# Multiplying the merge of two graph convolutions in plain float32, with rows as the result

## The diff under test

The third layer leaves its result in plain float32 only (`hbuf`). The merge takes 128 columns of `hbuf` as the stationary operand and the merge matrix `wm`, loaded unsplit, as the moving one, so its result has nodes as partitions. The bias `bmrow`, spread over all partitions once, is added to the residual by GpSimd ahead of time. The table of the last chain is one turn shorter.

```diff
-LAST_CHAIN = {0: ["h0"], 1: ["layer1"], 2: ["layer2"], 3: ["layer3"], 4: ["merge"], 5: ["rows"],
-              6: ["norm_a", "norm_b"], 7: ["normT"], 8: ["gates"], 9: ["top_a"], 10: ["top_b"],
-              11: ["rank", "close"]}
+LAST_CHAIN = {0: ["h0"], 1: ["layer1"], 2: ["layer2"], 3: ["layer3"], 4: ["merge", "rows"],
+              5: ["norm_a", "norm_b"], 6: ["normT"], 7: ["gates"], 8: ["top_a"], 9: ["top_b"],
+              10: ["rank", "close"]}
...
+            sp.dma_start(wm[:, :, :], wsm[:, 2 * LAYERS * D:].rearrange("p (i d) -> p i d", i=2)).then_inc(wm_in, 16)
             load_x(1)
...
+            def residual(j):
+                pool.wait_ge(xres_in, 16 * j + 16)
+                pool.wait_ge(bm_row, 1)
+                nc.gpsimd.tensor_tensor(rows(xres[:, :]), rows(xres[:, :]),
+                                        bmrow[:, :].rearrange("p (o d) -> p o d", o=1).to_broadcast([P, JT, D]), ALU.add)\
+                    .then_inc(rows_plus, 1)
...
             for j in range(CLOSED + 1):
+                residual(j)
                 make_rows(j)
                 scatter(j)
...
+            residual(BLOCKS - 1)
...
                 elif name == "merge":
-                    for half in range(2):
-                        pe.wait_ge(h_split, 8 * j + 6 + half + 1)
-                        at = slice((2 * LAYERS + half) * D, (2 * LAYERS + half + 1) * D)
-                        last = three(lay[0][:, :], Wsh[:, at], Wsl[:, at], lh[:, half, :], ll[:, half, :],
-                                     half == 0, half == 1)
-                    last.then_inc(merge_psum, 1)
-                elif name == "rows":
-                    pe.wait_ge(merge_sb, j + 1)
-                    turn_rows(lay[1], [hbuf[:, 0, t * P:t * P + P] for t in range(JT)]).then_inc(merge_rows, 1)
+                    pe.wait_ge(h_last, 2 * j + 2)
+                    for t in range(JT):
+                        for half in range(2):
+                            last = pe.matmul(lay[1][:, t * P:t * P + P], hbuf[:, half, t * P:t * P + P], wm[:, half, :],
+                                             start=half == 0, stop=half == 1)
+                    last.then_inc(merge_rows, 1)
...
                 if isinstance(b, int) and b == 1:
                     pe.wait_ge(w_lo, 1)
                     pe.wait_ge(small_split, 3)
+                    pe.wait_ge(wm_in, 16)
+                    pe.wait_ge(bm_spread, 1)
+                    pe.matmul(lay[0][:, 0:D], ones[:, :], bmrow[:, :], start=True, stop=True).then_inc(bm_psum, 1)
...
-                        nc.scalar.activation(hbuf[:, half, :], lay[half][:, :], ACT.Relu, bias=bias)
-                        nc.scalar.activation(lh[:, half, :], lay[half][:, :], ACT.Relu, bias=bias)\
-                            .then_inc(h_hi, 1)
-                elif name == "merge":
-                    act.wait_ge(merge_psum, j + 1)
-                    nc.scalar.activation(hbuf[:, 0, :], lay[0][:, :], ACT.Identity,
-                                         bias=smallS[:, C_BM:C_BM + 1]).then_inc(merge_sb, 1)
+                        plain = nc.scalar.activation(hbuf[:, half, :], lay[half][:, :], ACT.Relu, bias=bias)
+                        if l == LAYERS:
+                            plain.then_inc(h_last, 1)
+                        else:
+                            nc.scalar.activation(lh[:, half, :], lay[half][:, :], ACT.Relu, bias=bias)\
+                                .then_inc(h_hi, 1)
...
-                    for half in range(2):
-                        dve.wait_ge(h_hi, 8 * j + 2 * l + half + 1)
+                    for half in range(2 if l < LAYERS else 0):
+                        dve.wait_ge(h_hi, 6 * j + 2 * l + half + 1)
                         low(ll[:, half, :], hbuf[:, half, :], lh[:, half, :]).then_inc(h_split, 1)
                 elif name == "rows":
                     dve.wait_ge(merge_rows, j + 1)
-                    dve.wait_ge(xres_in, 16 * j + 16)
+                    dve.wait_ge(rows_plus, j + 1)
                     wait(dve, keep_out, 16 * j)
                     nc.vector.tensor_tensor(keep[:, :], lay[1][:, :], xres[:, :], ALU.add).then_inc(xn_done, 1)
...
+                if isinstance(b, int) and b == 1:
+                    dve.wait_ge(bm_psum, 1)
+                    nc.vector.tensor_copy(bmrow[:, :], lay[0][:, 0:D]).then_inc(bm_row, 1)
...
+                            nc.vector.tensor_scalar(bmrow[:, :], ident[:, :], smallS[:, C_BM:C_BM + 1], None, ALU.mult)\
+                                .then_inc(bm_spread, 1)
```

More of the change, by code:

```diff
@@ L138, in gnn_mixture @@
         hbuf = sb("hbuf", [P, 2, NB])
+        wm = sb("wm", [P, 2, D])
+        bmrow = sb("bmrow", [P, D])
         lh = sb("lh", [P, 2, NB], F32R)
@@ L238, in gnn_mixture @@
         h_hi, h_split, lay_done = sem("h_hi"), sem("h_split"), sem("lay_done")
-        merge_psum, merge_sb, merge_rows = sem("merge_psum"), sem("merge_sb"), sem("merge_rows")
+        h_last, merge_rows, rows_plus = sem("h_last"), sem("merge_rows"), sem("rows_plus")
+        wm_in, bm_spread, bm_psum, bm_row = sem("wm_in"), sem("bm_spread"), sem("bm_psum"), sem("bm_row")
         xn_done, ln_step, sd_done = sem("xn_done"), sem("ln_step"), sem("sd_done")
@@ L549, in gnn @@
                     if s == 0 and not (isinstance(b, int) and b < 2):
-                        pe.wait_ge(h_split, 8 * (b - 2) + half + 1)
+                        pe.wait_ge(h_split, 6 * (b - 2) + half + 1)
                     at = slice(half * D, half * D + D)
@@ L567, in stage @@
                     for half in range(2):
-                        pe.wait_ge(h_split, 8 * j + 2 * (l - 1) + half + 1)
+                        pe.wait_ge(h_split, 6 * j + 2 * (l - 1) + half + 1)
                         at = slice((half * LAYERS + l - 1) * D, (half * LAYERS + l) * D)
@@ L655, in body @@
                     pe.wait_ge(small_split, 3)
+                    pe.wait_ge(wm_in, 16)
+                    pe.wait_ge(bm_spread, 1)
+                    pe.matmul(lay[0][:, 0:D], ones[:, :], bmrow[:, :], start=True, stop=True).then_inc(bm_psum, 1)
                 for g, _, stages, tile in turns:
                     for name in stages:
-                        if name not in ("h0", "norm_a", "norm_b", "top_b", "close"):
+                        if name not in ("h0", "rows", "norm_a", "norm_b", "top_b", "close"):
                             stage(name, b - 1)
@@ L697, in stage @@
                 if name == "h0":
-                    wait(act, merge_psum, j)
+                    wait(act, merge_rows, j)
                     for half in range(2):
@@ L863, in stage @@
                     for half in range(2):
-                        dve.wait_ge(h_hi, 8 * j + half + 1)
+                        dve.wait_ge(h_hi, 6 * j + half + 1)
                         nc.vector.scalar_tensor_tensor(out=ll[:, half, :], in0=sums[par][half][:, :],
```

## What the kernel has to compute

```python
def conv(x, a, eps, W, b):
    ax = a @ x
    h = ax + (1.0 + eps[0]) * ax
    for i in range(3):
        h = relu(h @ W[i].T + b[i])
    return h

out1 = conv(layernorm(x), adj, eps1, W1, b1)
out2 = conv(x2, adj, eps2, W2, b2)
x = x + concatenate((out1, out2), axis=1) @ Wm.T + bm
x = x + ffn(layernorm(x))        # top 2 of 8 experts, 128 -> 512 -> 128
```

## Where the time went without the edit

| | before |
|---|---|
| median of 3 runs | 656.0 us |
| profiled execution, its own time | 654.69 us |
| span of its profile | 652.6 us |
| mean granted TensorE clock | 0.986 |
| TensorE busy | 590.7 us (91%) |
| VectorE busy | 397.1 us (61%) |
| ScalarE busy | 378.7 us (58%) |
| GpSimd busy | 199.7 us (31%) |
| TensorE in the chain that ended last | 61% |

### Its profile

One profiled execution on the slowest core, in us unless ns is written; L12 is line 12 of the kernel. 1 busy time (PEld: TensorE's weight loads), 2 busy tenths in 40 slices (PEclk: granted clock), 3 DMA queues, 4 the chain that ended last, 5 costly groups with the idle time before them and its releaser, 6 DMA issues.

```text
span 652.6 us, 9865 instructions
## 1 busy us (share of the span) xinstructions
PE 590.7 (91%) x2896; PEld 478.9 (73%) x2896; DVE 397.1 (61%) x1095; ACT 378.7 (58%) x724; POOL 199.7 (31%) x210
## 2 busy tenths in 40 slices
PE   3776799999999998999999999999999969999980
PEld 3444587788788786878878877787888868889870
DVE  6887857556755655665576577666456644344462
ACT  4334475566546546656664755665597738577660
POOL 3332511230150141024015012301535475545552
PEclk9899999999999999999999999999999989999996
DMA  7545354564474555356456475646758648876894
GB/s 290 174 144 174 138 191 135 183 204 160 150 207 154 176 172 176 134 172 210 161 177 177 163 219 162 213 142 208 232 168 255 192 127 245 260 245 216 261 307 145
DMA packets 46064, 124.29 MB, mean 190 GB/s; under 512 B 7136, under 2 KB 13024, under 8 KB 46016
## 3 DMA queue, kind: packets, MB, share of 16 engines
q1 hardware_dynamic: 41184, 113.84, 55.0%
q0 software_dynamic: 4544, 9.38, 3.9%
q10 hardware_dynamic: 288, 0.52, 0.2%
HBM read 106.02 MB, written 17.69 MB: 190 GB/s over the span
## 4 chain that ended last, share of the span: by engine, by line
PE 61%; DVE 15%; DMA 9%; issue 6%; ACT 4%; POOL 3%; SPq 0%; POOLq 0%; DVEq 0%; ACTq 0%
PE acc L539 8%; PE acc L540 8%; PE acc L541 8%; PE up L539 7%; PE up L540 7%; PE up L541 7%; DVE Al L801 4%; PE ty L629 4%; DMA results<-tyr,xr 4%; PE lay L539 3%; PE lay L541 3%; PE lay L540 2%; DMA wbuf<-wraw 2%; DMA xr<-slots 2%; POOL results L502 2%
## 5 line engine op out<-in xcount | busy, mean ns | idle before, releaser
L801 DVE TENSOR_TENSOR Al<-raw,Ah 128x512 fp32r<-128x512 f32 x256 | 181.3, 728 | 75.5 <-ACT Ah L674 73.9
L674 ACT ACTIVATE Ah<-raw 128x512 fp32r<-128x512 f32 x256 | 157.3, 631 | 89.0 <-PE acc L541 46.9
L539 PE MATMUL up<-Ah,Xh 128*128 128x512 f32 x256 | 106.3, 415 | 28.7 <-DVE Al L801 15.9
L502 POOL DMA_INDIRECT results<-tyr,xr x78 | 79.6, 1021 | 81.1 <-DVE tyr L1040 68.0
L539 PE MATMUL acc<-Ah,Xh 128*128 128x512 f32 x256 | 102.7, 401 | 0.0
L540 PE MATMUL up<-Al,Xh 128*128 128x512 f32 x256 | 102.2, 399 | 0.0
L541 PE MATMUL up<-Ah,Xl 128*128 128x512 f32 x256 | 102.0, 398 | 0.0
L494 POOL DMA_INDIRECT slots<-rowsrc,slots x64 | 69.3, 1083 | 105.5 <-DVE slots L934 83.9
L540 PE MATMUL acc<-Al,Xh 128*128 128x512 f32 x256 | 101.1, 395 | 0.0
L541 PE MATMUL acc<-Ah,Xl 128*128 128x512 f32 x256 | 101.1, 395 | 0.0
L539 PEld LDWEIGHTS up<-Ah,Xh 128*128 128x128 f32 x256 | 48.8, 190 | 49.7 <-DVE Al L801 21.1
(11 more groups left out here) (168 smaller groups left out, 866.9 us busy)
## 6 DMA issues: line engine op xcount, KB each, us to landing
raw<-adj_l SPq DMA_DIRECT2D x128, 512.0 KB, 3.6
wbuf<-wraw SPq DMA_DIRECT2D x39, 516.0 KB, 4.0
xr<-slots SPq DMA_DIRECT2D x39, 130.0 KB, 2.9
yin<-results SPq DMA_DIRECT2D x14, 256.0 KB, 4.8
slots<-empty SPq DMA_DIRECT2D x8, 390.0 KB, 4.6
th<-x_rows SPq DMA_DIRECT2D x8, 256.0 KB, 2.7
rawx<-x_rows SPq DMA_DIRECT2D x8, 256.0 KB, 3.0
xres<-x_rows SPq DMA_DIRECT2D x8, 256.0 KB, 4.1
```

Source lines behind the costliest of these rows:

```text
L502: pool.indirect_dma_start(out=result_rows[:, :], in_=tyr[:, i % YR, a * D:a * D + D], in_offset=None, out_offset=bass.IndirectOffsetOnAxis ...
L539: pe.matmul(ps, wh, ih, start=start, stop=False)
L674: return nc.scalar.activation(dst, src, ACT.Copy)
L801: return nc.vector.tensor_tensor(dst, src, f(hi), ALU.subtract)
```

## Timing with the edit

Change in run time: +0.88%.

| | before | after |
|---|---|---|
| median | 656.0 us (654.26 to 660.65, 5 runs) | 662.58 us (661.63 to 663.78, 5 runs) |
| ratio after to before | | 1.0088, 95% interval 1.0059 to 1.0116 |
| profiled execution, its own time | 654.69 us | 663.28 us |
| span of its profile | 652.6 us | 661.4 us |
| mean granted TensorE clock | 0.986 | 0.982 |

The kernel became slower by about 0.9%. ScalarE has 12.2 us less to do, and that shows nowhere in the time.

A forecast was written before the change was run, and what follows sets the result against it. TensorE was taken to bound the kernel in the blocks. From 656 us, 7 x 0.85 + 2.6 = 8.6 us were to go, startup to give back about 0.5, the last chain about zero: 648 us, range 643 to 655.

The forecast's parts named there:

- 8.6 us won inside the convolution: Seven merges inside the convolution: 0.85 us saved in each plus 2.6 us of TensorE's wait gone, 8.6 us in all.
- 0.5 us given back at the start: Startup, bounded by VectorE: the bias row and the extra load cost about 0.5 us of the gain.
- eight float32 ones of 256 columns in 1.73 us: Merge on TensorE: this row as upper bound for the eight added float32 multiplications of 128 columns; 1.1 us held likelier.
- the four transposes: Merge on TensorE, per block: four transposes go, 0.55 us, with six merge multiplications 1.95 us removed.
- 0.85: Each block: TensorE's saving from the cheaper merge, 0.2 to 0.85 us, likely 0.85.
- TensorE's time for the merge sets a block's length: Block from 134.7 to 189.4 us: TensorE bounds the kernel there, busy 54.40 of 54.70 us.
- The 2.6 us of TensorE's wait for the normalised rows: Convolution blocks: rows ready before turn 13 start the residual sum earlier; the wait, 2.6 us in all seven, should go.
- The last chain's shorter table: Last block's chain, one turn shorter: an earlier scatter only moves TensorE's 7 us of idling, so about zero.
- about 660 us by a delayed scatter: Counter-case: earlier scatter delays one more tile's results, float32 costs its upper bound; slower by over 1% had chance 0.09.
- relief of ScalarE and VectorE: Each block: evacuations and subtractions that go, three of about 0.69 us on ScalarE, two on VectorE, pay little by themselves.

## Review

### Why the prediction was wrong

The prediction was 648 us (643 to 655), faster, from 8.6 us won inside the convolution and 0.5 us given back at the start. Measured were 656.0 us before and 662.58 after. Two terms failed: the 0.5 us at the start was 6.6 us, and of the 8.6 us in the convolution about 0.7 us came, 0.1 us in each of seven blocks. With these, 656.0 + 6.6 - 0.7 is 661.9 us.

**The main cause is a collision at the end of the first block that the prediction did not see.** It had put the new work at the start at 0.5 us, without a row for it. That work holds one VectorE operation of 0.27 us that spreads the bias. It moved the next one, the scaling of two epsilons, from 0.11 us ahead of GpSimd's clearing of a 128 x 6240 tile to 0.09 us behind its start. The end of the scaling was held until the clearing ended, 5.34 us instead of 0.16. The subtractions behind it, whose results (`Al`, the low parts of `adj`) TensorE waits for, started at their usual pace, but their ends too came only then. TensorE idled for 5.27 us, against 0.45 before the change, and then ran for 4.4 us at the lower clock (0.50), about 2.0 us more; the second block's first layer came 6.6 us later. It is shown both ways: with GpSimd made to start the clearing behind the scaling, the whole change takes 655.2 us, level with the kernel before (ratio 0.9988, interval 0.9961 to 1.0015); with that one 0.27 us operation put into the kernel before and nothing else, it takes 663.66 us against 655.23.

The trace of the kernel before had a warning: a 128 x 8 subtraction of VectorE is recorded there with 2.38 us, up to the end of a GpSimd subtraction of 2.63 us that began just ahead of it. The prediction did not look at what GpSimd does in the first block. The Trainium skill, page "SBUF — State Buffer", section "Who interferes with whom", says that VectorE and GpSimd share a pair of ports as an exclusive lock, that a VectorE `tensor_scalar` can enter a two-port mode, in which whichever of the two engines issues first keeps the pair for its whole instruction and the other is blocked fully, and that a VectorE operation with two inputs in SBUF contends with a GpSimd instruction that reads SBUF and not with one that only writes it. This case's traces agree: the scaling, begun second, is held until the clearing ends, the subtraction with two inputs is held by GpSimd's subtraction, and with the clearing put behind the scaling the `Al` subtractions with two inputs run at full pace (four in 2.48 us) under the clearing, which only writes. That the scaling ran in a two-port mode no trace here shows.

**The merge was priced wrongly, on both sides.** The prediction held "eight float32 ones of 256 columns in 1.73 us" to be an upper bound for eight of 128 columns, and 1.1 us likelier. But the eight are records, not multiplications: an expert tile has four plain float32 multiplications of 256 columns in the code, and 39 tiles have 312 records, two for each. So one of 256 columns costs 0.43 us, one of 128 columns about 0.22, and eight take 1.73 us by that row; 1.78 us were measured. The supposed upper bound was the price. The removed side was too dear: the four transposes were read from the start of one weight load to the next as 0.55 us, while they take 0.45 in the chain of waits, where each piece begins when the one before it ends. Removed are 1.40 + 0.45 = 1.85 us and added 1.78: 0.07 us a block by the sum, 0.1 us measured (54.66 to 54.56 us), not 0.85. That TensorE's time for the merge sets a block's length was right: with half of it left out a block got 0.90 us shorter, and the kernel 5.7 us faster (a less clean comparison: in its profile the expert tiles got shorter too). The Trainium skill, page "FP8 and Floating Point Precision", section "TensorE Precision Notes", gives true float32 four passes through the array. The rows come near to that ratio: 256 columns cost 0.43 us in plain float32 and about 0.12 in one float32r multiplication; how many passes float32r takes no run here shows.

**The 2.6 us of TensorE's wait for the normalised rows did not go.** It was to vanish because the merged rows lie ready ahead of turn 13 of the block's 32. It is 2.4 us in the kernel after. In VectorE's program the residual sum (`keep`) still stands in turn 13, behind an `Al` subtraction, which waits 2.49 us for ScalarE's `Ah`, which waits for TensorE's turn with the merge in it to end. The merge of the block shown starts at 162.65 us; VectorE behind it, in the timeline of the kernel after:

```profile
166.69 0.69 DVE L814 TENSOR_TENSOR Al<-raw,Ah 128x512 fp32r<-128x512 f32 x1 [2.49 <-ACT Ah L688]
...
167.30 0.68 DVE L890 TENSOR_TENSOR keep<-lay,xres 128x512 f32<-128x512 f32 x1
```

From the sum to the transposes of the normalised rows it takes no less than before: 5.89 us, before the change 5.69. Rows that are ready earlier are of no use to an engine that is not there yet; this step is read from the timeline and was not tried by itself.

**The last chain's shorter table was rightly put at about zero:** the expert tiles take 184.6 us from their first multiplication to the end, 184.4 before. So the way by which the prediction held a slower kernel possible, about 660 us by a delayed scatter, was not the one taken; that this figure lies close to the 662.58 us measured is luck. **That relief of ScalarE and VectorE pays nothing by itself was right too:** ScalarE is busy 12.2 us less, and without the collision the whole change is level with the kernel before.

### What to carry to other kernels

An operation of 0.3 us can cost 20 times its length where it moves a neighbour across the start of a long operation of another engine. Before adding work to VectorE, look at what GpSimd does in that very stretch, and look for VectorE records that are far longer than their size; order the two with a wait instead of leaving it to 0.1 us of luck. And before a row prices an operation, count the code's operations against the row's records.

### What the runs showed of the hardware that was not expected

- A `tensor_scalar` of 128 x 2 elements, 0.16 us by itself, had a record of 5.34 us under a GpSimd clearing that began 0.09 us earlier, in two kernels alike. In the kernel that puts the clearing behind it the same operation took 0.15 us.
- Under that held operation VectorE went on: four subtractions of 128 x 512 started 0.60 us apart, as they do elsewhere, and all four ended within 0.1 us behind the held one. Here only the ends of the records show the collision. Behind the 128 x 8 subtraction, which GpSimd's subtraction held, it was otherwise: the next operation started only 2.30 us after it.
- Behind idle times of 5.27 and 5.25 us of TensorE the granted clock was 0.50, for 4.4 and 2.7 us. Behind those at the jump back of the loop over blocks, 4.1 to 5.0 us of which are a gap of VectorE's sequencer without a releaser in the profile, it fell in three of five profiles and stayed at 1.00 in two, the shortest gap (4.14 us) being one of these two and 4.65 us the other. What tells these cases apart stays open.
